# Linear attention of two layers moved out of the edge passes into stages of its own, with filler matmuls in those passes

**Profile.** The page is one execution under the profiler, slowest core; times in us unless marked ns, Lnnn a source line. Parts: engine busy times, 40 slices in busy tenths (PEclk is TensorE's granted clock), DMA queues, the critical chain, the costliest instruction groups (busy, mean ns, idle before and its releaser), DMA issues. The chain is left out here.

```text
span 7830.9 us, 89819 instructions
## 1 busy us (share of the span) xinstructions
PE 5814.7 (74%) x21954; PEld 3665.6 (47%) x21954; DVE 4058.4 (52%) x9875; ACT 2727.9 (35%) x7590; POOL 3063.3 (39%) x3135
## 2 busy tenths in 40 slices
PE   5564677777984788866966777897788848997476
PEld 3332454543542555542534553454565535665243
DVE  7875456662112899955245334214466675556401
ACT  2533366651220344410104432111555515554010
POOL 1775444522771666610007750000455505553001
PEclk9999677677997788878988888898777666887588
DMA  2534211110001655500013330000333313333122
GB/s 90 153 104 129 52 32 37 38 19 26 2 2 43 167 158 160 159 20 13 0 47 106 105 72 2 23 1 20 97 89 94 91 41 110 91 100 73 57 103 71
DMA packets 268803, 547.54 MB, mean 70 GB/s; under 512 B 86992, under 2 KB 136589, under 8 KB 263949
## 3 DMA queue, kind: packets, MB, share of 16 engines
q0 software_dynamic: 134496, 314.63, 16.1%
q1 hardware_dynamic: 133932, 228.62, 9.1%
HBM read 493.99 MB, written 49.00 MB: 69 GB/s over the span
## 5 line engine op out<-in xcount | busy, mean ns | idle before, releaser
L1459 POOL DMA_INDIRECT L3a_edges_rows<-scratch_L3a,L3a_edges_index x416 | 404.9, 973 | 922.2 <-DMA L3a_edges_last<-order_dst_last 544.9
L1459 POOL DMA_INDIRECT L_edges_rows<-scratch_L_kv,L_edges_index x416 | 511.2, 1229 | 436.1 <-PE L_edges_ps_sum L1704 194.1
L628 POOL DMA_INDIRECT L_edges_rows<-scratch_L,L_edges_index x416 | 393.6, 946 | 609.9 <-SPq L612 483.5
L1459 POOL DMA_INDIRECT L_edges_rows<-scratch_L,L_edges_index x416 | 409.4, 984 | 537.8 <-DVE L_edges_msg L1506 290.0
L1459 POOL DMA_INDIRECT L3b_edges_rows<-scratch_L3b,L3b_edges_index x416 | 398.9, 959 | 413.6 <-PE L3b_edges_ps_sum L1704 246.1
L482 POOL DMA_INDIRECT scratch_by_dst<-dst_record,dst_dest x400 | 442.5, 1106 | 271.6 <-DVE dst_dest L334 150.0
L2481 DVE TENSOR_TENSOR L_experts_gated_h<-L_experts_hidden,L_experts_ps_g 128x800 f32<-128x800 f32 x112 | 110.6, 987 | 694.1 <-PE L_experts_ps_g L2434 694.1
L1580 DVE TENSOR_TENSOR L_acc<-L_edges_ps_sum,L_acc 128x264 f32 (+1 forms) x832 | 357.2, 429 | 155.6 <-PE L_edges_ps_sum L1704 86.0
L482 POOL DMA_INDIRECT scratch_by_src<-src_record,src_dest x400 | 383.1, 958 | 139.1 <-issue 121.7
L2472 ACT ACTIVATE L_experts_hidden<-L_experts_ps_h,L_eb_sb 128x400 f32<-128x400 f32 x320 | 189.8, 593 | 665.3 <-PE L_experts_ps_h L2427 665.3
L1704 PE MATMUL L3a_edges_ps_sum<-L3a_edges_rows,L3a_edges_hot 128*128 128x264 f32 x832 | 378.3, 616 | 1.3 <-DVE L_acc L1580 1.2
(11 more groups left out here) (771 smaller groups left out, 13195.9 us busy)
## 6 DMA issues: line engine op xcount, KB each, us to landing
x<-scratch_dst_key_rows SPq DMA_DIRECT2D x50, 512.0 KB, 4.9
x<-scratch_src_key_rows SPq DMA_DIRECT2D x50, 512.0 KB
L_experts_w<-in_L_w SPq DMA_DIRECT2D x16, 1024.0 KB
L_edges_rows<-scratch_L,L_edges_index POOLq DMA_INDIRECT x832, 2.8
L_edges_lo_rows<-order_src_lo_rows SPq DMA_DIRECT2D x52, 256.0 KB
L3a_edges_lo_rows<-order_dst_lo_rows SPq DMA_DIRECT2D x52, 256.0 KB
L3b_edges_lo_rows<-order_dst_lo_rows SPq DMA_DIRECT2D x52, 256.0 KB
x<-scratch_dst_lo_rows SPq DMA_DIRECT2D x50, 256.0 KB, 3.7
```

The source lines that it names most:

```text
L628: pool.indirect_dma_start(rows[:, n % RING, k, :], None, row_table, bass.IndirectOffsetOnAxis(index[:, t:t + 1].bitcast(U32), 0)).then_inc ...
L1459: pool.indirect_dma_start(rows[:, n % RING, k, 0:RW], None, row_table, bass.IndirectOffsetOnAxis(index[:, t:t + 1].bitcast(U32), 0)).then_ ...
```

**Timings so far.**

- median of 3 runs: 7826.95 us (7817.87 to 7835.87)
- the profiled execution, its time and span: 7832.94 us, span 7830.9 us
- mean granted TensorE clock: 0.81 of full speed
- TensorE matmul / weight load busy: 5814.7 us (74%) / 3665.6 us (47%)
- VectorE, ScalarE, GpSimd busy: 4058.4 us (52%), 2727.9 us (35%), 3063.3 us (39%)

**Computes.**

```python
def _L0_gnn_ref(...):                      # edge attention of layer 0 (4 heads of 64)
    messages = h_fwd[src] * direction[:, 0:1] + h_rev[src] * direction[:, 1:2]
    scores = leaky_relu(einsum('ef,hf->eh', messages, attn_forward[0]))
    exp_scores = exp(scores - scores.max(axis=0))
    norm = exp_scores / (segment_sum(exp_scores, dst)[dst] + 1e-10)
    outs = [segment_sum(messages * norm[:, hd:hd + 1], dst) for hd in range(H)]

def gat_layer(...):                        # edge attention of layer 3, twice: 4 heads of 64, then 1 of 256
    e = leaky_relu(alpha_s[src] + alpha_d[dst])
    w = exp(e - segment_max(e, dst)[dst])
    out = segment_sum(xW[src] * (w / segment_sum(w, dst)[dst]), dst)

def _L0_mix_ref(x, Wq, Wkv, Wproj, bproj): # linear attention, 8 heads of 32; _L3_mix_ref has the same core
    q, k = elu(x @ Wq) + 1, elu(x @ Wk) + 1
    D_inv = 1 / maximum(einsum('nd,d->n', q, k.sum(0)), 1e-6)         # per head
    attn = einsum('nd,de->ne', q, einsum('nd,ne->de', k, v)) * D_inv  # per head
    return attn @ Wproj + bproj
```

**Modification.**

- The guest class of the linear attention is deleted, and both edge passes that held it run without a guest.
- A function `linear_attention` runs three stages one after the other, behind the edge pass of layer 0 and ahead of that of layer 3: queries (the existing helper `layers`), context of keys and values (the existing helper `context`), and a new stage `attention_out`. It loads its weights first. The guest multiplied the context by the output weights once; the stage multiplies the weighed rows by them. The denominators of all 8 chunks are made in one PSUM bank, so the matrix `spread` grows from 2 to 8 chunks.
- In an unguested pass of kind "dual" or "add" TensorE gets 12 or 9 matmuls a block whose result nobody reads (128x128 bf16 by 512 columns, into a PSUM bank of their own), at four places between the steps of the maxima. The sums have 4 banks in place of 3.
- The second pass of layer 3 keeps its guest (the dense layers behind the linear attention) and has no filler.

```diff
-class LinearMix:
...
+IDLE = {"dual": (4, 3, 3, 2), "add": (1, 3, 3, 2)}
...
-    BANKS = 3 if guest else 4 if kind == "dot" else 5
+    filled = kind != "dot" and not guest
+    BANKS = 3 if guest else 4
+    AT_SCORE, AT_ROWS, AT_CHAIN, AT_BACK = IDLE[kind] if filled else (0, 0, 0, 0)
...
+        if filled:
+            ps_idle = s.ps("ps_idle", [P, 512])
+            idle = kit.pick[:].rearrange("p e n -> p (e n)").bitcast(BF16)
...
+                def stay_busy(count):
+                    for _ in range(count):
+                        nc.tensor.matmul(ps_idle[:], idle[:, 0:P], idle[:, 0:512], start=True, stop=True)
...
                     if new:
                         turn_scores(n, c)
+                    stay_busy(AT_SCORE)
                     if new:
                         row_maxima(n, c)
                     add(BANKS)
+                    stay_busy(AT_ROWS)
...
                     if new:
                         column_maxima(n, c)
                     add(BANKS + 1, BANKS + 2)
+                    stay_busy(AT_CHAIN)
                     if new:
                         turn_back(n, c)
                         spread_factor(n, c)
                     add(*range(BANKS + 3, SB))
+                    stay_busy(AT_BACK)
...
+def linear_attention(kit, name, m, xn, wq, wk, wv, wo, dst, floor, plus, shrink, bias=None):
+    q = m(f"{name}_q", [P, 2, NP])
+    ctx, den = m(f"{name}_ctx", [P, 2, D]), m(f"{name}_den", [P, 2, DEN + HEADS * NC])
+    spread, = m.loaded("spread")
+    layers(kit, f"{name}_queries", [Layer(wq, xn, q, func="elu1")])
+    context(kit, f"{name}_context", xn, wk, xn, wv, 2, ctx, True, den=den, scale=1.0 / shrink)
+    attention_out(kit, f"{name}_out", q, ctx, den, spread, wo, dst, floor, plus, shrink, bias)
...
+def attention_out(kit, name, q, ctx, den, spread, wo, dst, floor, plus, shrink, bias=None):
...
+                for c in range(NC):          # TensorE
+                    for h in range(2):
+                        ins = nc.tensor.matmul(ps_den[0:HEADS * NC, 0:CW],
+                                               den[:, h, DEN - HEADS * c:DEN - HEADS * c + HEADS * NC], chunk(q, h, c),
+                                               start=c == 0 and h == 0, stop=c == NC - 1 and h == 1)
+                ins.then_inc(summed, 1)
+                through(0)                   # ctx x q, 2 matmuls
+                pe.wait_ge(inverted, 1)
+                for c in range(NC):
+                    for h in range(2):
+                        if c:
+                            pe.wait_ge(kept, 2 * c - 1 + h)
+                        nc.tensor.matmul(ps_spread[:, h, 0:CW], spread[0:HEADS * NC, c, h, :], inv[:], start=True,
+                                         stop=True).then_inc(spreads, 1)
+                    if c:
+                        out(c - 1)           # wo x weighed rows, 4 matmuls
+                    if c + 1 < NC:
+                        through(c + 1)
+                out(NC - 1)
...
-        edge_pass(kit, "L0_edges", "dual", order, scratch["L0"], None, 4, 64, acc,
-                  lambda s: LinearMix(kit, s, xn, ("L0_wq", "L0_wk", "L0_wv", "L0_wp", "spread", "L0_bp"), 1e-6, 0.0, 1.0, x,
-                                      True))
+        edge_pass(kit, "L0_edges", "dual", order, scratch["L0"], None, 4, 64, acc)
...
+    with Memory(kit) as m:
+        wq, wk, wv, wp, bp = m.loaded("L0_wq", "L0_wk", "L0_wv", "L0_wp", "L0_bp")
+        linear_attention(kit, "L0_mix", m, xn, wq, wk, wv, wp, x, 1e-6, 0.0, 1.0, bias=bp)
...
+    with Memory(kit) as m:
+        wq, wk, wv, wm = m.loaded("L3_mq", "L3_mk", "L3_mv", "L3_mm")
+        linear_attention(kit, "L3_mix", m, xn, wq, wk, wv, wm, msg, -3e38, 1e-6, float(N))
...
-        attend(kit, "L3a", 1, 4, lambda m2: xn, order, scratch["L3a"], acc,
-               lambda s: LinearMix(kit, s, xn, ("L3_mq", "L3_mk", "L3_mv", "L3_mm", "spread"), -3e38, 1e-6, float(N), msg, False))
+        attend(kit, "L3a", 1, 4, lambda m2: xn, order, scratch["L3a"], acc)
```

More of the change, by code:

```diff
@@ L886, in vector @@
             yield
-class LinearMix:
[L893 to L1034, removed]
-            act.wait_ge(self.joined, h + 1)
-            nc.scalar.copy(self.joint[:, h, :], ps[h][:, 0:D]).then_inc(self.joint_kept, 1)
-        yield
-        for g in range(self.TURNS):
-            for j in range(2 * G):
-                n = 2 * G * g + j
-                act.wait_ge(self.asked, n + 1)
-                if j >= 2:
-                    act.wait_ge(self.q_done, n - 1)
-                power(NT + n, j % 2, ps[j % 2][:, 0:CW], CW)
-                yield
-            for _ in range(2 * G + 4 + 2 * G):
-                yield
-    def vector(self, dve):
-        nc, kit, ps, G = self.nc, self.kit, self.ps, self.GROUP
-        link = Chain(dve, self.chain)
-        v = nc.vector
-        link(v.memset(self.den[:], 0.0))
-        for i in range(self.TILES):
-            if i < NT:
-                dve.wait_ge(self.raised, i + 1)
-                if i >= 2:
-                    dve.wait_ge(self.added, i - 1)
-                v.scalar_tensor_tensor(out=self.krow[:, i % 2, :], in0=ps[i % 2][:, 0:D], scalar=0.0,
-                                       in1=self.power[:, i % 2, 0:D], op0=ALU.max, op1=ALU.add).then_inc(self.kept, 1)
-            yield
-        dve.wait_ge(self.added, NT)
-        for h in range(2):
-            link(v.scalar_tensor_tensor(out=self.ctx_t[:, h, :], in0=ps[2][:, h * P:(h + 1) * P], scalar=1.0 / self.shrink,
-                                        in1=kit.heads[:], op0=ALU.mult, op1=ALU.mult))
-        for h in range(2):
-            at_ = self.PAD + 4 * h
-            ins = link(v.tensor_scalar(self.den[:, h, at_:at_ + 4], kit.heads[:, 0:P:32], ps[2][:, D + h:D + h + 1], None,
-                                       ALU.mult))
-        dve.sem_inc(self.masked, 1)
-        yield
-        yield
-        yield
-        for g in range(self.TURNS):
-            done = 2 * G * g
-            for j in range(2 * G):
-                dve.wait_ge(self.raised, NT + done + j + 1)
-                v.scalar_tensor_tensor(out=self.at(self.q, j % 2, j // 2), in0=ps[j % 2][:, 0:CW], scalar=0.0,
-                                       in1=self.power[:, j % 2, :], op0=ALU.max, op1=ALU.add).then_inc(self.q_done, 1)
-                yield
-            yield
-            dve.wait_ge(self.counted, g + 1)
-            dve.wait_ge(self.q_done, done + 2 * G)
-            link(v.tensor_scalar(self.inv, ps[2][0:self.ROWS, 0:CW], self.floor, self.plus, ALU.max, ALU.add))
-            v.reciprocal(self.inv, self.inv).then_inc(self.inverted, 1)
-            yield
-            yield
-            for j in range(2 * G):
-                q = self.at(self.q, j % 2, j // 2)
-                dve.wait_ge(self.spreads, done + j + 1)
-                v.scalar_tensor_tensor(out=q, in0=ps[j % 2][:, 0:CW], scalar=self.shrink, in1=q, op0=ALU.mult,
-                                       op1=ALU.mult).then_inc(self.divided, 1)
-                yield
-            yield
-            for c in range(G):
-                for o in range(2):
-                    dve.wait_ge(self.made, done + 2 * c + o + 1)
-                    to = self.at(self.dst, o, G * g + c)
-                    if self.bias is not None:
-                        v.scalar_tensor_tensor(out=to, in0=ps[o][:, 0:CW], scalar=self.bias[:, o:o + 1], in1=to, op0=ALU.add,
-                                               op1=ALU.add).then_inc(self.out_done, 1)
-                    else:
-                        v.tensor_copy(to, ps[o][:, 0:CW]).then_inc(self.out_done, 1)
-                yield
-                yield
@@ new lines, with chunk, _, through @@
+HEADS = 8
+DEN = HEADS * (NC - 1)
+def attention_out(kit, name, q, ctx, den, spread, wo, dst, floor, plus, shrink, bias=None):
+    nc = kit.nc
+    with Stage(kit, name) as s:
+        inv = s.sb("inv", [HEADS * NC, CW])
+        by_head = s.sb("by_head", [P, 2, 2, CW])
+        a = s.sb("a", [P, 2, 2, CW])
+        ps_den = s.ps("ps_den", [P, 512])
+        ps_spread = s.ps("ps_spread", [P, 2, 512])
+        ps_ctx = s.ps("ps_ctx", [P, 2, 512])
+        ps_out = s.ps("ps_out", [P, 2, 512])
+        summed, inverted, spreads, kept, passed, weighed, made, taken, chain = (
+            s.sem(n) for n in ("summed", "inverted", "spreads", "kept", "passed", "weighed", "made", "taken", "chain"))
+        def chunk(y, f, c):
+            return y[:, f, c * CW:(c + 1) * CW]
+        with nc.Block() as block:
+            @block.tensor
+            def _(pe):
+                def through(c):
+                    for h in range(2):
+                        if c:
+                            pe.wait_ge(weighed, 2 * c - 1 + h)
+                        nc.tensor.matmul(ps_ctx[:, h, 0:CW], ctx[:, h, h * P:(h + 1) * P], chunk(q, h, c), start=True,
+                                         stop=True).then_inc(passed, 1)
+                def out(c):
+                    pe.wait_ge(weighed, 2 * c + 2)
```

(58 more changed lines are left out.)

**Forecast.** Each block's chain between VectorE and TensorE was taken to set the pace of both edge passes, no engine being full. 7827 us less 410 for the passes plus 370 for the stages gave about 7790; predicted 7800 us, between 7700 and 7920.

**Outcome.** Run time stayed within half a per cent, down by 0.42%.

The kernel went from 7828.84 us to 7796.76 us (medians of six runs each): a ratio of 0.9958 (95% interval 0.9946 to 0.9971), a gain of 0.3 to 0.5%. The profiled execution took 7799.96 us, with a span of 7798.2 us; the mean granted TensorE clock rose from 0.81 to 0.836.

What follows compares the result with a forecast made beforehand.

Steps and rivals of the forecast that it cites:

- the guest's own work: Layer 0's pass, second part: 1.04 us of VectorE work in each 14.45 us block, gone with the guest.
- the first parts would gain most: Both edge passes: their first parts, far slower per block before the change, gain most; no size given.
- The stages' price: Linear attention run alone in layers 0 and 3: 185 us each, twice making 370 us, all on the path.
- The step that failed: Both unguested passes: fillers fall into TensorE's waits for the scans and should keep its clock near full.
- the passes' term: Layer 0's pass falls from 875 to about 655 us, layer 3's first from 835 to about 645: some 410 us.
- the 11.3 us forecast: Layer 0's pass: a block of 14.45 us loses about 3.1 us with the guest, leaving some 11.3 us.
- the wait of 1.60 us for the last sums: Layer 0's blocks: VectorE waits 1.60 us for sums TensorE makes late at the low clock; gone with the guest.
- The strongest way to the other side: Both passes: clock near 0.7, slow fillers hold blocks, only some 110 us back, about 8090 us; slower overall had chance 0.32.

Runs made afterwards that it cites:

- layer 0's part alone: Changed kernel, but layer 3 keeps its linear attention as a guest as before the change: 7788.7 us, ratio 0.9945 to the kernel before.
- layer 3's part alone: Changed kernel, but layer 0 keeps its linear attention as a guest as before the change: 7839.1 us, ratio 1.0011 to the kernel before.

**Why the prediction was right, and where its terms were off.**

The prediction had 7800 us, with a range of 7700 to 7920 us, and leaned to faster: a gain of a few tens of us as the small difference of two large terms, some 410 us given back by the two edge passes that no longer carry the linear attention as a guest (its work dealt out over their blocks), and 370 us for the stages that do it alone. The time went from 7828.8 to 7796.8 us, ratio 0.9958 (0.9946 to 0.9971).

**The main cause.** The linear attention came off the chain between VectorE and TensorE that sets the pace of the two edge passes, and alone it costs nearly as much as it did as a guest. In the traces the two passes (each from the load of its index to the first work behind it) are 365 us shorter (197.5 and 167.9), and the stages cost 360 us (174.8 and 185.5). The 365 us have three parts. Without fillers, and with the three PSUM banks for the sums that the guest had left, the passes are 331 us shorter than before; the fourth bank adds 78 us (52.8 and 24.7); and the fillers cost 43 us (33.4 and 10.1). Without fillers the kernel took 7758.1 us, 38.7 us less. By timed runs layer 0's part alone gains 40 us and layer 3's part alone loses 10 us.

Where the 331 us went can be read from VectorE's waits. It runs the guest's work and the pass's in one order, and in layer 0's pass of the kernel before it waited for ScalarE's exponents of the guest's keys and queries, and for scores that TensorE turned behind the guest's matmuls (columns: waiter, releaser, us in total, times, longest):

```profile
DVE L_edges_mix_krow L1059 <- ACT L_edges_mix_power L1021: 71.4, 25, 7.1
DVE L_edges_mix_q L1078 <- ACT L_edges_mix_power L1021: 49.4, 16, 5.3
DVE L_edges_runs L1517 <- PE L_edges_ps_a L1659: 41.6, 20, 4.1
```

Without guest and fillers, on three banks, the first two are gone and the third is 1.3 us; VectorE also has 47.5 us less work in that pass. In layer 3's first pass the three waits were 40.6, 24.0 and 59.5 us (the third fell to 1.8 us), the work 48.7 us. Per block the prediction counted only the guest's own work of these, 1.04 us in a block of 14.45 us that had none of the waits for exponents; in the same pass the blocks with the guest's keys, up to 1142 us, took 17 to 22 us. It did say that the first parts would gain most.

**The stages' price was right.** It was forecast as 153,700 columns at the full clock, 128 us, raised to 185 us each for loads, barriers and a low clock at the start; 174.8 and 185.5 us were measured, with a granted clock of 0.91 and 0.90 while they run.

**The step that failed: that the fillers fit into TensorE's waits and hold its clock near full.** With it the passes' term was 410 us; measured were 365 us. The granted clock in the middle of layer 0's pass was 0.80. Blocks came at 11.1 to 11.7 us, near the 11.3 us forecast, or at 13.8 to 14.6 us. In a long one three fillers take 1.49 us, not 0.81, and the chain of maxima waits 1.38 and 1.32 us behind them. Taking the fillers out lowered the clock to 0.62 and still made the block 0.65 us shorter on average (12.1 against 12.8 us). With six fillers a block, all where nobody waits (behind the scores and at the end of a block), layer 0's pass fell from 704.5 to 641.8 us; with six, all in the chain, it rose to 749.6 us. So in layer 0 a filler in the chain cost more than the clock that it held gave back. In layer 3, where VectorE has its scores sooner, the end of the block is in the chain too, by the order in its timeline: the pass took 852.0 us with fillers there and behind the scores, 801.8 us with none.

On the clock, the Trainium skill says in "TensorE: Matmul & The Clock Gate", section "Part 1: The HAM clock gate", that the low clock is the default and that activity of the engine releases the high one. The runs agree in layer 0: 0.62 without fillers, 0.80 with twelve a block.

**A wait put down to the wrong cause.** The prediction let the wait of 1.60 us for the last sums go with the guest and with TensorE's low clock. With guest and fillers gone and three banks kept, the wait is still up to 1.6 us and comes 102 times in layer 0's pass, and the kernel took 7823.8 us. The fourth bank takes more than half of it away (44.8 us in place of 100.9 us over the pass); by the order of the program one more sum then runs ahead of the chain's last step.

**The strongest way to the other side** was that the clock stays near 0.7, the fillers take twice as long and hold the blocks at today's 14.4 us, and the kernel ends at about 8090 us. For half the blocks of layer 0's pass, 25 of 51, this came true. The kernel as a whole was far from it, and a low clock does not hold the blocks at 14.4 us by itself: without fillers it was lower than before the change (0.62), and blocks took 12.1 us. The pace hung on the guest and the banks, not on the clock alone.

**What stays open.** 23 of the 33 us between the two spans lie in layer 3's second pass (813.5 to 790.5 us, clock 0.77 to 0.80), whose instructions the change leaves as they were. In the five kernels without any linear attention as a guest it took 789.4 to 793.0 us, in the three that have it in a pass 805.7 to 813.5 us, also where only layer 0 had it. So it seems to belong to the change, but no run shows by what, and the prediction did not see it. The passes gave 45 us less than forecast, the stages cost 10 us less, and 28 us came from places that the forecast left out (23 us here, 5 us in layer 1); so that the forecast came so close is in good part luck. Nor does a run show what a fifth bank would give: by its code the kernel before would have taken five for an unguested pass of these kinds, and the change takes four.

**What to carry to other kernels.**

Count what a guest costs its host beside its own work: here VectorE's waits for ScalarE on the guest's account were 121 us of layer 0's pass, and the PSUM bank that it kept from the sums was worth 66 us of 7800. Work put in to keep TensorE's clock up belongs where no engine waits for TensorE's next answer, and the places have to be read from each pass's own timeline: the end of the block was good in layer 0 and bad in layer 3. Price moved work by the segments, and expect two large terms that nearly cancel to leave a result that small side effects decide.

**What the runs showed of the hardware.**

- The mean granted clock says little of the time: layer 0's pass took 671.1 us at 0.62, 704.5 us at 0.78 and 641.8 us at 0.79.
- Six filler matmuls a block, at places where no engine waits for TensorE, held the same clock in layer 0's pass (0.81 over its middle) as twelve (0.80); six in the chain of maxima, which also lengthen the block, only 0.68.
- Layer 3's second pass, with the same instructions and the same work, took 789.4 to 813.5 us in eight profiles, with granted clocks of 0.77 to 0.80.
